# Copying the attention output out of PSUM one exponential later, in the next tick

## The edit

`take_out` of a pair moves on ScalarE from slot 16 of tick `pair + 3`, between exponentials 16 and 17, to slot 0 of tick `pair + 4`, behind exponential 0 of that tick. ScalarE's loop gets one more tick for the last pair. What `take_out` waits for and computes stays as it is, and no other engine's program is touched.

```diff
-            for tick in range(pairs + 3):
+            for tick in range(pairs + 4):
                 for i in range(NX):
                     if live(tick - 2):
                         exponentials(tick - 2, i)
+                    if i == 0 and live(tick - 4):
+                        take_out(tick - 4)
                     if i == 3 and live(tick - 1):
                         negate(tick - 1)
-                    if i == NX - 2 and live(tick - 3):
-                        take_out(tick - 3)
```

## The computation

```python
Q, K, V = (to_heads(Q), to_heads(K), to_heads(V))
Q, K = (apply_rope(Q), apply_rope(K))
scores = jnp.einsum('bhqd,bhkd->bhqk', Q, K) / jnp.sqrt(jnp.float32(d_k))
causal = jnp.tril(jnp.ones((S, S), dtype=bool))
scores = jnp.where(causal, scores, -jnp.inf)
attn = jax.nn.softmax(scores, axis=-1)
out = jnp.einsum('bhqk,bhkd->bhqd', attn, V)
```

## The kernel as it stood

| | us |
|---|---|
| median of 3 runs (lowest to highest) | 2348.38 (2348.1 to 2353.64) |
| the profiled execution, its own time | 2353.64 |
| its span in the trace | 2351.9 |
| TensorE busy in the span | 1832.8 (78%) |
| VectorE busy | 1140.1 (48%) |
| ScalarE busy | 714.9 (30%) |
| first and last start of a matmul into `t_ps_o` | 1248.5 and 1791.3 |
| `take_out`, 32 times, median of one | 0.592 |

### Profiler output for the unedited kernel

One profiled execution on the slowest core, in us unless ns is written; L12 is line 12 of the kernel. 1 busy time (PEld: TensorE's weight loads), 2 busy tenths in 40 slices (PEclk: granted clock), 3 DMA queues, 4 the chain that ended last, 5 costly groups with the idle time before them and its releaser, 6 DMA issues. The chain is left out here.

```text
span 2351.9 us, 38537 instructions
## 1 busy us (share of the span) xinstructions
PE 1832.8 (78%) x10260; PEld 1201.5 (51%) x10261; DVE 1140.1 (48%) x2760; ACT 714.9 (30%) x1564; POOL 646.0 (27%) x1209
## 2 busy tenths in 40 slices
PE   4996676845399999566779999999995554477688
PEld 2665565644266666344445555555552443355454
DVE  1332343445422222577666666666661565333255
ACT  1442111111122222122206555565563111233222
POOL 2331000035400000777722232222221245000055
PEclk9997887855599999788879999999997565799899
DMA  6222212122312121555564555556532755333355
GB/s 248 83 85 94 75 38 75 47 83 84 108 63 65 62 64 52 151 171 165 162 107 64 87 77 79 90 75 98 73 55 78 224 177 186 110 107 107 112 172 163
DMA packets 223912, 247.92 MB, mean 105 GB/s; under 512 B 36419, under 2 KB 192067, under 8 KB 223555
## 3 DMA queue, kind: packets, MB, share of 16 engines
q1 hardware_dynamic: 176914, 175.30, 31.3%
q10 hardware_dynamic: 34608, 37.76, 4.7%
q0 software_dynamic: 12288, 33.57, 4.5%
HBM read 143.52 MB, written 102.76 MB: 105 GB/s over the span
## 5 line engine op out<-in xcount | busy, mean ns | idle before, releaser
L1490 DVE TENSOR_REDUCE t_row_max<-t_ps_s 128x1 f32<-128x1024 f32 (+7 forms) x512 | 382.3, 757 | 179.3 <-PE t_ps_s L1537 171.4
L1506 ACT ACTIVATE t_probs<-t_ps_st 128x512 f32<-128x512 f32 x576 | 325.8, 596 | 228.6 <-PE t_ps_st L1551 226.9
L1551 PE MATMUL t_ps_st<-t_qs,t_ks 128*128 128x512 f32 (+3 forms) x768 | 277.2, 408 | 0.8 <-ACT t_probs L1506 0.5
L1469 POOL TENSOR_SCALAR_AFFINE_SELECT t_probs<-t_probs 128x128 f32<-128x128 f32 x512 | 140.2, 301 | 392.4 <-ACT t_probs L1506 389.9
L1535 PE MATMUL t_ps_s<-t_ks,t_qs 96*128 96x512 f32 (+3 forms) x768 | 233.1, 358 | 2.3 <-DVE t_row_max L1490 1.9
L1551 PEld LDWEIGHTS t_ps_st<-t_qs,t_ks 128*128 128x128 f32 x768 | 132.0, 192 | 126.5 <-ACT t_probs L1506 100.4
L1567 PE MATMUL t_ps_o<-t_probs,t_vs 128*17 128x256 f32 (+1 forms) x2560 | 185.1, 363 | 0.4 <-issue 0.4
L1535 PEld LDWEIGHTS t_ps_s<-t_ks,t_qs 96*128 96x128 f32 x768 | 136.1, 190 | 22.0 <-DVE t_row_max L1490 15.0
L927 PE MATMUL r_ps_logits<-r_w_gate,r_xnt 128*128 128x8 f32 (+1 forms) x256 | 58.8, 354 | 107.5 <-ACT r_xnt L953 100.8
L775 POOL DMA_INDIRECT gathered_dram<-r_xs,r_pos x128 | 129.4, 1011 | 40.5 <-issue 39.9
L1033 PE MATMUL m_ps_h<-w_sb,m_xt 128*128 x288 | 137.5, 600 | 0.0
(11 more groups left out here) (258 smaller groups left out, 3168.1 us busy)
## 6 DMA issues: line engine op xcount, KB each, us to landing
m_x_t<-gathered_dram SPq DMA_DIRECT2D x152, 128.0 KB, 2.0
outputs_dram<-m_y ACTq DMA_DIRECT2D x152, 128.0 KB, 1.8
qkt_dram<-d_qkt SPq DMA_DIRECT2D x32, 512.0 KB, 3.7
t_qs<-qkt_dram SPq DMA_DIRECT2D x128, 128.0 KB, 5.8
t_ks<-qkt_dram SPq DMA_DIRECT2D x128, 128.0 KB, 6.4
xi_dram<-xi SPq DMA_DIRECT2D x32, 256.0 KB, 2.1
b_xi<-xi_dram SPq DMA_DIRECT2D x8, 1024.0 KB, 5.1
headst_dram<-t_att SPq DMA_DIRECT2D x32, 256.0 KB, 7.5
```

The source lines that it names most:

```text
L1469: nc.gpsimd.affine_select(out=diag, in_=diag, compare_op=ALU.is_ge, fill=0.0, base=0, pattern=[[1, P]], channel_multiplier=-1).then_inc(ma ...
L1490: nc.vector.reduce_max(row_max[:, p % 2, head * NC + qc:head * NC + qc + 1], ps_s[i % 2][:, 0:(qc + 1) * P], AXX).then_inc(unit_ready, 1)
L1506: nc.scalar.activation(probs[:, p % 2, i // NST, base:base + STC], ps_st[i % 2][:], ACT.Exp, scale=HD ** -0.5).then_inc(exp_ready, 1)
L1551: last = nc.tensor.matmul(ps_st[i % 2][:, col:col + width], ks[:, at, kc * P:(kc + 1) * P], qs[:, at, q0:q0 + width], start=True, stop=True)
```

## On the chip

New time over old: 1.0084, so slower.

| | before | after |
|---|---|---|
| median, us (lowest to highest) | 2349.59 (2348.10 to 2353.64) | 2370.55 (2366.78 to 2371.61) |
| ratio to before, with its 95% interval | | 1.0084 (1.0065 to 1.0102) |
| the profiled execution, its own time | 2353.64 | 2370.33 |
| its span | 2351.9 | 2368.6 |
| first to last start of a matmul into `t_ps_o` | 1248.5 to 1791.3, 542.8 us | 1244.7 to 1808.1, 563.4 us |

The changed kernel is 21.0 us slower by the medians, and its fastest run (2366.78 us) is slower than the slowest of the kernel before (2353.64 us). In the traces the stretch of the attention averages grew by 563.4 - 542.8 = 20.6 us. The spans differ by only 16.7 us because the attention happened to begin 3.8 us earlier in this execution (its first memset of `t_ps_o` stands at 1178.4 against 1182.2 us), in a part that the change does not touch.

What follows compares the result with a forecast made beforehand. TensorE was taken to bound the attention; a 0.75 us stall less 0.15 us coming back left 0.6 us a tick, in 30 ticks 18 us, so 2366 us, 0.8% slower, with a range of 2356 to 2377 us.

Steps and rivals of the forecast that it cites:

- What bounds the attention: Attention: TensorE sets the pace, busy 179.95 of 180 us; ScalarE, busy 107.42 us, matters only where TensorE waits for it.
- The main cause: Border of ticks: copy behind exponentials 17 and 0 delays the next pair's first average step; TensorE stalls 0.75 us a tick.
- the view that the order on ScalarE: Rival in the experiments, border of ticks: copy and two exponentials back to back cost by themselves, 15 to 21 us above control.
- The place of the copy: ScalarE, border of ticks: copy from about 1496.91 to 1497.50, average step near 1497.6 in place of 1496.83.
- What comes back at unit 2: TensorE, unit 2: its 0.26 us wait for VectorE's reduction of unit 0 overlaps the stall; 0.15 us a tick taken off.
- The last ticks: End of attention: 0.6 us in each of 30 ticks, 18 us; end unchanged, since the last copy waits for the last average step.
- The way to no loss: Border of ticks: hidden waits absorb the stall, exponential 17 gains 31 times 0.2 us, 2342 us; chances 0.04 faster, 0.09 same.

## Review

### Why the prediction was right

The 21 us are time in which TensorE, the bottleneck of the attention, waits for the moved copy. One turn of the pipeline is a tick of 18 slots. In slot i TensorE makes a chunk of transposed scores, chunk i, and ScalarE turns it into probabilities, exponential i; exponential 17 is the last of one tick, exponential 0 the first of the next. An average step is eight matmuls into the one tile of sums. In TensorE's order a tick begins with chunk 0, unit 0 (scores that VectorE reduces), the first average step, chunk 1.

**What bounds the attention: right.** The forecast said that TensorE sets the pace, so that a copy moved on ScalarE matters only where TensorE waits for it. TensorE was busy for 179.95 of 180 us before. A second copy put in the old place, 0.48 us of ScalarE's time in each tick, moved the kernel by 2.2 us only, and left the 28 ticks that have units at 17.74 us each.

**The main cause: right, and shown.** The forecast said that the copy, put behind exponentials 17 and 0, would end after TensorE had reached the first average step of the next pair, which must wait for it since the sums have one PSUM tile. Before the change the copy ended 0.60 us ahead of that step. After it the copy starts at 1501.28 and ends at 1501.88, the step loads its first weights at 1501.95, and TensorE has been idle for 0.70 us. Such a stall stands in each of the 28 ticks that have units, 19.4 us together. The idle time ahead of the average steps rose from 0.4 to 23.1 us in the whole kernel; the stage grew by 20.6 us. Changing what stands between copy and step changes the loss with it:

| kernel | idle ahead of the step in a tick, us | tick longer by, us | stage longer by, us | time less that of the kernel before, us |
|---|---|---|---|---|
| first average step in slot 1, old copy | 0 | 0 | 0.4 | 2.0 |
| old place, copy made twice | 0 | 0 | 1.4 | 2.2 |
| copy behind exponential 17 alone | 0.20 | 0.13 | 5.8 | 7.3 |
| changed kernel, step in slot 1 | 0.28 | 0.21 | 7.9 | 8.6 |
| changed kernel | 0.70 | 0.63 | 20.6 | 21.0 |

The ticks are those with units, 17.74 us long before. The stage is the time from the first to the last start of a matmul into the sums, 542.8 us before. The fourth row has the same order on ScalarE as the fifth: with only the waiting step one slot later, 12 us of the loss come back. That excludes the view that the order on ScalarE, or the later store that goes with it, costs by itself. With the step moved one slot further, behind unit 2, the idle time ahead of it is gone, but nothing is gained, since another wait takes its place (told in the last section).

The Trainium skill, "PSUM — Partial Sum Buffer", section "Engine vs sequencer instructions", states that ScalarE's queue is strict FIFO. By that rule the copy, ready long before, has to wait for exponential 0, and the trace agrees: the last step of the old sums started at 1499.43 and took 0.41 us by its modelled end, but the copy started at 1501.28, 0.49 us behind exponential 0.

**The place of the copy: right to 0.03 us.** From the first matmul of chunk 17, the forecast had exponential 17 after 0.54 us, the copy after 1.52 us and the average step after 2.21 us. Measured were 0.54, 1.51 and 2.18 us. The step itself came 1.44 us after that matmul before, so it is 0.74 us later, where 0.75 us were forecast. The copy starts 0.49 us behind the exponential ahead of it although each takes about 0.60 us; the forecast had read that pitch from the trace of before, and in all of these traces it is 0.48 to 0.50 us. The signal from copy to step was assumed at 0.1 us, without a source; after the change 0.07 us lie between them. The Trainium skill, "Perfetto Trace Analysis", section "DVE / Act Engine Instruction (TENSOR_ADD, Activation, etc)", states that the end in the profile is when the writes are acknowledged and the semaphore update is pushed; the trace agrees as far as it can show this: with the first average step in slot 1 the next exponential started at 1514.78, but the step's weights were loaded only at 1514.98, 0.07 us behind the copy's end at 1514.91.

**What comes back at unit 2: right in kind, a little too large.** The forecast took 0.15 us off, because unit 2 had waited 0.26 us for VectorE's reduction of unit 0, which goes on during the stall. That wait is gone. From the weight load of the first average step to that of unit 2 it was 1498.29 - 1496.83 = 1.46 us before and 1503.31 - 1501.95 = 1.36 us after, so 0.10 us came back. The net price of a tick was forecast at 0.6 us and measured at 0.63 us.

**The last ticks: the term that was mis-sized most.** The forecast took one price, 0.6 us, times 30 ticks, 18 us, and put the last tick, which has no exponential 0, at nothing. In the 28 ticks with units the price is 0.63 us, 17.6 us in all. The other 3 us are in the last three ticks, where no units are left.

```profile
1776.75 0.61 ACT L1513 ACTIVATE t_att<-t_ps_o 128x512 f32<-128x512 f32 x1
...
1777.46 0.63 PE L1567 MATMUL t_ps_o<-t_probs,t_vs 128*17 128x256 f32 x8 [1.24 <-ACT t_att L1513]
...
1791.24 0.63 PE L1567 MATMUL t_ps_o<-t_probs,t_vs 128*17 128x256 f32 x8 [1.24 <-ACT t_att L1513]
...
1803.61 0.59 ACT L1513 ACTIVATE t_att<-t_ps_o 128x512 f32<-128x512 f32 x1
...
1804.27 1.67 PEld L1567 LDWEIGHTS t_ps_o<-t_probs,t_vs 128*17 128x17 f32 x36 [1.40 <-issue]
```

In two of them nothing of a unit 0 stands between chunk 0 and the step, so the whole wait shows: 1.24 us each, where TensorE had not waited before, and here the profile names the copy. In the last tick the copy stands behind exponential 17 alone, from 1803.61 to 1804.20, and the step loads its first weights at 1804.27. TensorE's matmuls have been idle for 1.22 us there. Before the change it was 0.45 us:

```profile
1787.46 2.78 PE L1567 MATMUL t_ps_o<-t_probs,t_vs 128*17 128x256 f32 x48 [0.45 <-issue]
```

These are 1.24 + 1.24 + 0.77 = 3.25 us, of which some 0.3 us come back in the same ticks: from the first average step to the next chunk 17 they took 11.72 and 11.47 us before, 11.56 and 11.34 us after. That makes 20.6 us in the stage where 18 us were forecast.

**The way to no loss: did not happen.** It said that hidden waits take up the stall and that exponential 17, freed earlier, gains 0.2 us a tick. Exponential 17 did start earlier, 0.54 us after the first matmul of chunk 17 in place of 0.73 us, and this brought nothing, since chunk 1, which wants it, stands in TensorE's order behind the average step, which now waits longer.

### What to carry to other kernels

Before an instruction is moved on an engine that is not the bottleneck, find who waits for it on the engine that is, and write down the two times: when its result is there and when it is wanted. The old place had 0.60 us to spare, which held even a second copy (0.48 us) almost for nothing; the new one was 0.7 us too late in each of 28 ticks, and 1.2 us in two of the last three, where less of TensorE's other work stands ahead of the waiting step. When work is moved on the bottleneck engine to hide such a wait, look at what it was filling: with the waiting average step one slot later 12 of 21 us came back; two slots later nothing did, as the next unit then waited 0.96 us for VectorE.

### What the runs showed that was not expected

With the copy in its old place, the first two average steps moved from slots 0 and 2 to slots 2 and 3, behind unit 2, cost 21.5 us (2371.00 against 2349.48 us), although TensorE did the same work. Unit 2 has to wait until VectorE has reduced unit 0, which takes 1.23 us, and the step in slot 0 was filling that time. Without it unit 2 started no earlier, 2.90 us behind the first matmul of chunk 17 in both kernels, and its weight loads waited 0.80 us for VectorE in place of 0.26 us. Together with the moved copy the same move took 2371.81 us: the wait for the copy was gone, and the wait for VectorE, 0.96 us, stood in its place.
